# A two-layer attention and experts kernel: rows scattered straight to expert slots, maxima split into three bf16 parts, and new orders of the steps

## What was changed

It has five parts.

1. First attention, rows to slots: GpSimd instead of VectorE normalises the router's rows, into xnR (four buffers), and a second indirect DMA scatters them to xs_d at the slot of each token. SP's store to xn0_d is gone. Each expert's region in xs_d has 8192 + 128 slots; the rows behind the last filled slot of a region are written with zeros by SP after the counts are known.
2. First experts: no gathers. SP loads token numbers and rows of a tile, both by plain DMAs from the tile's start; GpSimd only scatters results. It no longer waits for the zeroing of c_d first.
3. First attention, VectorE: the counts start at the slot numbers, so adding them goes; the mask is made in one step straight from the integer index; the slot is found by a maximum straight into integers. The normalisation zS for the batch two ahead moves ahead of choose_a.
4. Second attention, maxima: VectorE splits the negated maxima into three parts, each read by its upper 16 bits as bf16. They are transposed by one bf16 product with a bf16 identity, and the 16 products with pickb (which now sums three rows) are bf16.
5. Second attention, orders: TensorE runs values_b ahead of the transposes; ScalarE copies xnT ahead of the inputs, and takes the router's exponentials behind the copy of vS; VectorE runs choose ahead of second_norm and leaves out three conversions; the mask sum stays late (masks).

VectorE in the first attention, before: from dest_a of one batch to the maxima of the next (names: posw, pos, dest_f and dest are the slot of each token, cst_i its number).

The diff, cut to its core:

```diff
@@ -185,7 +186,7 @@
-        ids = sb("ids", [P, TILES0], I32)
+        ids = denT[:, 0:TILES0].bitcast(I32)
...
+        xnR = big[:, 8704:8704 + 4 * P].rearrange("p (u d) -> p u d", d=P)
+        nm_part = [nm.rearrange("p (g k) -> p g k", g=NG)[:, :, 4 * k:4 * k + 4] for k in range(3)]
+        nm_up = nm.bitcast(BF16).rearrange("p (k o) -> p k o", o=2)[:, :, 1]
+        nm_upper = [nm_up.rearrange("p (g k) -> p g k", g=NG)[:, :, 4 * k:4 * k + 4] for k in range(2)]
...
@@ -482,18 +488,28 @@
+            sp.wait_ge(s_filled, 1)
+            for e in range(E0):
+                at = sp.value_load(filled_i[0:1, e:e + 1], min_val=0, max_val=E0 * REGION0)
+                n = 9 if e == E0 - 1 else 1
+                sp.dma_start(xs_d[bass.ds(at, n * P), :].rearrange("(p a) d -> p a d", a=n),
+                             zeros[:, :].unsqueeze(1).to_broadcast([P, n, P])).then_inc(s_pad, 16)
...
+            sp.wait_ge(s_pad, 16 * E0)
...
                 sp.dma_start(ids[:, j:j + 1], list0_d[bass.ds(at, P), :]).then_inc(s_ids[k], 16)
+                if positive(n := j + 1 - RING):
+                    sp.wait_ge(s_gt, n)
+                    sp.nop(nofuse=True)
+                sp.dma_start(xg[:, k, :], xs_d[bass.ds(at, P), :]).then_inc(s_ids[k], 16)
...
@@ -806,7 +825,7 @@
-                        last = mm(core[0:T, g, c * P:(c + 1) * P], pick[r, c, 0:T], nmT[r, :],
+                        last = mm(core[0:T, g, c * P:(c + 1) * P], pickb[r, c, 0:T], nm3T[r, :],
...
@@ -850,7 +869,7 @@
-                    tr(m0[:, 0:P], nm[:, :], ident).then_inc(s_nmt, 1)
+                    mm(m0[:, 0:P], nm_up, identb[:, :], start=True, stop=True).then_inc(s_nmt, 1)
...
@@ -1151,10 +1171,22 @@
+                    g_.indirect_dma_start(out=xs_d, out_offset=bass.IndirectOffsetOnAxis(
+                        ap=dest[:, t5.bs, 0:1], axis=0), in_=xnR[:, t5.batch % 4, :],
+                        in_offset=None).then_inc(s_sc[t5.bs], 16)
...
+                    normalise(xnR[:, t2.batch % 4, :], xres[:, t2.batch, :], st_n).then_inc(s_xn, 1)
...
@@ -1189,22 +1221,21 @@
-            experts(TILES0, 0, 6, xn0_d, y0_d, tile_rows, tile_rows, ids_there)
+            for j in range(TILES0):
+                if j == NB // 2 + 4:
+                    context_roots()
+                ids_there(j)
+                scatter(Unit(0, 0, RING, j), j % RING, y0_d, tile_rows(j))
...
@@ -1375,16 +1405,12 @@
-                v_.tensor_tensor(posw[:, 0:E0], pos[:, 0:E0], slot0, ALU.add)
-                after()
-                v_.tensor_tensor(pos[:, 0:E0], posw[:, 0:E0], mask_f[:, 0:E0], ALU.mult)
-                after()
-                v_.tensor_reduce(dest_f[:, 0:1], pos[:, 0:E0], AX.X, ALU.add)
-                after()
-                if positive(n := v.pair(16)):
+                v_.tensor_tensor(posw[:, 0:E0], pos[:, 0:E0], mask_b[:, 0:E0], ALU.mult)
+                if positive(n := v.pair(32)):
                     dve.wait_ge(s_sc[s], n)
                 v_.tensor_scalar(tokid[:, s:s + 1], tokid[:, s:s + 1], 2.0 * P, None, ALU.add)
-                copy(dest[:, s, 0:1], dest_f[:, 0:1]).then_inc(s_dest, 1)
+                after()
+                v_.tensor_reduce(dest[:, s, 0:1], posw[:, 0:E0], AX.X, ALU.max).then_inc(s_dest, 1)
...
@@ -1659,10 +1685,11 @@
-                v_.tensor_reduce(nm[:, :].rearrange("p (g k) -> p g k", g=NG)[:, :, 0:4],
-                                 core[:, :, 0:4 * T].rearrange("p g (c t) -> p g c t", c=4),
-                                 AX.X, ALU.max, negate=True).then_inc(s_nm, 1)
+                v_.tensor_reduce(nm_part[0], core[:, :, 0:4 * T].rearrange("p g (c t) -> p g c t", c=4),
+                                 AX.X, ALU.max, negate=True)
+                after()
+                v_.tensor_tensor(nm_part[1], nm_part[0], nm_upper[0], ALU.subtract)
+                after()
+                v_.tensor_tensor(nm_part[2], nm_part[1], nm_upper[1], ALU.subtract).then_inc(s_nm, 1)
...
```

More of the change, by code:

```diff
@@ L1157, in half_a @@
                     rstd(st_n, s_nadd, t2.n(1, 1)).then_inc(s_nrstd, 1)
+                    pool.wait_ge(s_nrstd, t2.n(1, 1))
+                    pool.nop(nofuse=True)
+                    if positive(n := t2.pair(32) - 32):
+                        pool.wait_ge(s_sc[t2.bs], n)
+                        pool.nop(nofuse=True)
+                    if positive(n := t2.n(1, -1)):
+                        pool.wait_ge(s_xnt, n)
+                        pool.nop(nofuse=True)
+                    normalise(xnR[:, t2.batch % 4, :], xres[:, t2.batch, :], st_n).then_inc(s_xn, 1)
             pipeline_a(pool, half_a)
@@ L1191, in experts @@
                 for j in range(n + lag):
-                    if base == 0 and j == NB // 2 + 4:
-                        context_roots()
                     if j < n:
@@ L1346, in _ @@
             dve.wait_ge(s_const, 48)
+            copy(count0[:, :], slot0)
+            copy(pickb[:, :, :], pick)
+            copy(identb[:, :], ident)
             copy(ltri[:, :], xx[:, :]).then_inc(s_made, 1)
@@ L1419, in half_a @@
                 u, t, t2, t3, t4, h2 = at(0), at(-1), at(-2), at(-3), at(-4), at(2)
-                if t3:
-                    dve.wait_ge(s_nrstd, t3.n(1, 1))
-                    if positive(n := t3.pair(16)):
-                        dve.wait_ge(s_xnd[t3.bs], n)
-                    normalise(xnS[:, t3.bs, :], xres[:, t3.batch, :], st_n).then_inc(s_xn, 1)
                 if u:
@@ L1432, in half_a @@
                     reciprocals_a(t)
+                if h2:
+                    dve.wait_ge(s_hrstd, h2.n(1, 1))
+                    if positive(n := h2.n(1, 0)):
+                        dve.wait_ge(s_ht, n)
+                    normalise(zS[:, :], xres[:, h2.batch, :], st_h).then_inc(s_z, 1)
                 if t4:
@@ L1438, in half_a @@
                         .then_inc(s_res, 1)
+                    if t3:
+                        dve.wait_ge(s_xn, t3.n(1, 1))
                     after()
                     norm_stats(st_n, xres[:, t2.batch, :], s_nvar)
[L1441 to L1445 removed]
                 if t:
@@ L1463, in _ @@
             after()
-            v_.tensor_scalar(nt_i[:, :], count0[0:1, :], float(P - 1), None, ALU.add)
+            copy(filled_i[:, :], count0[0:1, :]).then_inc(s_filled, 1)
+            v_.tensor_tensor(nt_f[:, :], count0[0:1, :], cst[0:1, 224:232], ALU.subtract)
+            after()
+            v_.tensor_scalar(nt_i[:, :], nt_f[:, :], float(P - 1), None, ALU.add)
             after()
@@ L1618, in choose, with masks @@
                 after()
[L1619 removed]
+                v_.tensor_tensor(oh4[:, :, :], iota64.unsqueeze(1).to_broadcast([P, TOPK, E1]),
+                                 i8[:, 0:TOPK].unsqueeze(2).to_broadcast([P, TOPK, E1]), ALU.is_equal)
+            def masks(v):
                 after()
[L1621 to L1626 removed]
+                v_.tensor_reduce(mask_b[:, :], oh4[:, :, :].rearrange("p k e -> p e k"), AX.X, ALU.max)\
+                    .then_inc(s_mask, 1)
             def positions(v):
@@ L1702, in half_b @@
                     first_norm(h2)
+                if t5 and t5.a:
+                    choose(t5)
                 if t6 and t6.a:
@@ L1708, in half_b @@
                     dve.wait_ge(s_nrstd, t3.gb(1, 1))
-                    dve.wait_ge(s_xnd[t3.bs], t3.pair(16) + 16 * (NB // 2))
+                    if positive(n := t3.pair(16)):
+                        dve.wait_ge(s_xnd[t3.bs], n)
                     normalise(xnS[:, t3.bs, :], xres[:, t3.batch, :], st_n).then_inc(s_xn, 1)
                 if t5 and t5.a:
-                    choose(t5)
+                    masks(t5)
                 if t:
```

101 lines of the change are left out of this document (43 added, 58 removed).

## The computation

```
x = x + xattn0(ln(x), ctx)      # 16 heads of 8, softmax over 120 context rows
x = x + experts0(ln(x))         # 8 experts of 512, one for each token (argmax of a router)
x = x + xattn1(ln(x), ctx)      # two blocks: 16 heads of 32, self (128 keys), then context (120 keys), each with an MLP
x = x + experts1(ln(x))         # 64 experts of 64, top 4 for each token, weighted, 128 slots each
```

## The kernel as it stood

| | us |
|---|---|
| median of three runs | 2693.37 |
| profiled execution, own time | 2692.71 |
| its span | 2691.0 |
| first attention | 0 to 576 |
| first experts | 590 to 786 |
| second attention | 786 to 2390 |
| second experts, final sum | 2390 to 2691 |

### One profiled run, no edit

How to read it: one execution, slowest core, us unless ns; L and a number is a source line. 1 busy time by engine, 2 the same in 40 slices (tenths; PEclk the granted TensorE clock), 3 DMA queues, 4 the chain that set the end, 5 groups by cost and what they waited for, 6 DMA issues and landing times. The chain is left out here.

```text
span 2691.0 us, 91904 instructions
## 1 busy us (share of the span) xinstructions
PE 2365.1 (88%) x33576; PEld 1821.1 (68%) x33576; DVE 2012.4 (75%) x6291; ACT 1605.7 (60%) x3346; POOL 1558.9 (58%) x2518
## 2 busy tenths in 40 slices
PE   6888888858768999999999999999999999975766
PEld 5666666647666777777777777777777777753544
DVE  4788888866454788888888888888888888754449
ACT  4556555624434777777777777777777777751110
POOL 1223333337753566666766676676667666646767
PEclk9999999979888999999999999999999999975555
DMA  6223111112110011100000000000000000001128
GB/s 138 65 65 104 50 41 43 42 29 52 42 36 5 7 40 40 38 8 9 9 6 9 8 8 6 8 8 8 7 8 9 8 6 8 5 5 32 48 89 264
DMA packets 129310, 95.31 MB, mean 35 GB/s; under 512 B 42367, under 2 KB 111697, under 8 KB 128482
## 3 DMA queue, kind: packets, MB, share of 16 engines
q1 hardware_dynamic: 109922, 72.53, 9.9%
q0 software_dynamic: 18944, 16.91, 2.4%
HBM read 51.59 MB, written 39.03 MB: 34 GB/s over the span
## 5 line engine op out<-in xcount | busy, mean ns | idle before, releaser
L1227 POOL DMA_INDIRECT list_d<-pay,dest x256 | 268.4, 1048 | 150.0 <-DVE dest L1328 79.6
L1128 POOL TENSOR_SCALAR st_h<-st_h 128x1 f32<-128x1 f32 x192 | 43.8, 228 | 505.0 <-DVE st_h L1334 496.9
L1663 DVE TENSOR_REDUCE rdx<-core 128x16 f32<-128x1920 f32 (+1 forms) x128 | 282.9, 2210 | 54.9 <-PE core L771 54.9
L1071 ACT ACTIVATE kbd<-core 128x1024 f32<-128x1024 f32 (+1 forms) x256 | 245.9, 1012 | 12.2 <-PE core L809 12.2
L804 PE MATMUL core<-qT,pTm 32*128 32x128 f32 (+1 forms) x4096 | 220.7, 285 | 0.4 <-ACT rdx L1057 0.4
L809 PE MATMUL core<-rdx,cst 32*128 32x128 f32 (+1 forms) x4096 | 207.9, 273 | 0.0
L771 PEld LDWEIGHTS core<-pTm,qT 32*128 32x128 f32 x4096 | 125.8, 186 | 98.2 <-issue 95.2
L804 PEld LDWEIGHTS core<-qT,pTm 32*128 32x128 f32 (+1 forms) x4096 | 162.4, 185 | 19.0 <-issue 10.5
L1088 ACT ACT_TABLE_LOAD x128 | 164.2, 1283 | 2.3
L809 PEld LDWEIGHTS core<-rdx,cst 32*128 32x128 f32 (+1 forms) x4096 | 163.6, 186 | 0.0
L1066 ACT ACT_TABLE_LOAD x124 | 159.1, 1283 | 2.2
(11 more groups left out here) (240 smaller groups left out, 7021.6 us busy)
## 6 DMA issues: line engine op xcount, KB each, us to landing
c_d<-zeros SPq DMA_DIRECT2D x64, 256.0 KB
big<-c_d SPq DMA_DIRECT2D x64, 256.0 KB, 3.5
xn_d<-xnS SPq DMA_DIRECT2D x128, 64.0 KB
big<-in_w SPq DMA_DIRECT2D x3, 2048.0 KB, 8.9
yb<-y_d SPq DMA_DIRECT2D x64, 64.0 KB, 1.9
list_d<-pay,dest POOLq DMA_INDIRECT x256, 2.2
out<-big SPq DMA_DIRECT2D x64, 64.0 KB
big<-in_w1T SPq DMA_DIRECT2D x4, 512.0 KB, 4.8
```

What stands on the lines that cost most here:

```text
L1071: af(pTb[0:u.T, 2 * k:2 * k + 2, :], core[0:u.T, 2 * k:2 * k + 2, :], ACT.Exp, scale=SCALE).then_inc(s_pexp, 1)
L1227: g_.indirect_dma_start(out=list1_d, out_offset=bass.IndirectOffsetOnAxis(ap=dest[:, v.bs, k:k + 1], axis=0), in_=pay[:, v.bs, k, :], in_o ...
L1663: v_.tensor_reduce(nm[:, :].rearrange("p (g k) -> p g k", g=NG)[:, :, 0:4], core[:, :, 0:4 * T].rearrange("p g (c t) -> p g c t", c=4), AX ...
```

## On the chip

Faster: a run takes 4.5% less time than it did.

The changed kernel takes 2570.26 us (median of 4 runs, 2565.64 to 2574.55) against 2693.72 us before: ratio 0.9546, 95% interval 0.9527 to 0.9565. The profiled execution is the longest of the four, 2574.55 us with a span of 2572.8; its span is 118.2 us shorter than that of before.

The account below looks back on a forecast made before the run. Bounds: VectorE in first attention, GpSimd's gather and scatter issue in first experts, TensorE in second attention, VectorE close behind. Terms -42 - 30 - 72 = -144 us took 2692.71 to 2549 us; range 2505 to 2605.

Parts of the forecast that it names:

- First attention, -42: First attention: 0.7 us saved per tile over 60 full tiles, -42 us; ends 0 and -65 us.
- VectorE's savings and the change of the bound: First attention: VectorE saves 1.11 us per tile, to 7.07; TensorE then decides at 7.45, without the late zS.
- The normalisation on GpSimd, counted at nothing: First attention: GpSimd's normalised rows might reach TensorE late, between 0 and 1.06 us; nothing was counted.
- the rival with GpSimd: First attention: GpSimd's new work blocks VectorE for 0.63 us per tile, 38 us; total 2587 us, chance 0.12.
- Start of the experts, +4: Start of first experts: SP's zero blocks must land before the first rows load; +4 us, range 0 to +8.
- Experts, -34: First experts: without gathers, 32 tiles at 2.30 us, 40 at 2.05, plus 6 make 162 instead of 196 us, -34.
- The stop of 11.4 us goes: First experts: TensorE's stop during GpSimd's context_roots disappears, as eight result buffers cover five or six tiles of missing scatters.
- Second attention, -72: Second attention: a half falls from 12.21 to 11.65 us, -0.56 x 128 = -72 us; ends 0 and -100.
- Narrow products as dear as wide ones: Second attention: bf16 products gain nothing, only 0.19 us per half stays, 24 us; total 2597 us, chance 0.11.
- serial products: Second attention: row groups run one after another, +0.74 us per half, total 2716, or about 2648 by the skill; chance 0.02.
- SyncE as the experts' bound: First experts: SP limits tiles at about 2.5 us, so only the stop goes; total 2571 us, chance 0.08.
- Late row scatters: First attention: row scatters land so late that VectorE waits before each destination; total 2820 us, chance 0.03.

Follow-up runs that it names:

- the eight profiles: Profiles of the changed kernel and seven follow-up kernels with the first attention unchanged; that stage ends between 527.7 and 539.4 us, median 532.
- The paced kernel: Changed kernel, but SyncE waits in each first-attention tile for the normalised rows three tiles before, spreading the zero stores and weight loads; 2551.6 us, ratio 0.948.
- the short exponential: Changed kernel, but ScalarE's second exponential per first-attention tile takes 120 instead of 480 columns from the ninth tile on; 2551.39 us, ratio 0.9494.
- the combined kernel: Changed kernel with zero stores spread over the first attention, context_roots four tiles earlier, and the pad behind the last expert's rows split; 2539.74 us, ratio 0.9444.

## Afterwards

### Why the prediction was nearly right, and where it failed

The time lies in the stated range, 21 us above the forecast. Point by point:

- **First attention, -42: wrong by 27**, or by 20 with the median of the eight profiles. The failed step is "SP stores no rows here any more, which costs and wins nothing: no one waits for it". Nobody waited for the store, but SyncE itself waited in it, and that wait was the clock for 16 MB of zeros and the weights behind it in program order. The paced kernel gets -32.7 us in this stage and is 18 us faster in all; by the median of the eight profiles the stage comes 22 us earlier instead of 14.5, and the pace brings 11. What is then left of the 42, some 9 us, is the tile (7.58 where 7.45 to 7.5 was expected: the stop in the score rows) and long tiles, which still add 19.5 us where they added 14 before; what causes those is open.
- **VectorE's savings and the change of the bound: right.** No wait for zS, and TensorE's round decides. This is read from the waits; no run undoes the parts of the change in this stage one by one. That TensorE's floor would hold a new stop, on ScalarE's exponential, was not seen; it is worth 0.19 us per tile by the short exponential.
- **The normalisation on GpSimd, counted at nothing: right, by 0.36 us.** The row of VectorE's zS normalisation went from 346 to 456 ns on average in that stage, where the rival with GpSimd had 0.63 us more for one instruction: in 23 of 36 tiles it takes about 0.53 us and ends with GpSimd's list scatter beside it, in twelve about 0.31, and seven of these lie wholly beside the same scatter. TensorE waits for no zS. The Trainium skill, "SBUF — State Buffer", section "SBUF: two separate sides", has a GpSimd instruction and one of VectorE in a two-port mode exclude each other for a whole instruction; the trace agrees in kind in the 23 tiles, with about 0.2 us as its size, and not in the seven, where both ran at once.
- **Start of the experts, +4: +7.7**, at the end of its range; 2 to 3 us of it is the landing of the eight spare blocks, by the combined kernel.
- **Experts, -34: -31.7, by two errors that cancel.** "The stop of 11.4 us goes" failed: 8.6 us of it stayed, since VectorE needed the roots' result and not only the buffers. The other tiles ran at TensorE's own 1.90 us, where 2.05 was taken.
- **Second attention, -72: -77.7, right in sum and half.** The bf16 block came out at 0.05 to 0.06 where 0.08 was estimated, the fp32 one beside it grew, and TensorE saved 0.13 per pair instead of 0.14; values_b was worth 0.30 instead of 0.19. The working treated the subtractions and the moved choice as terms to be added. They are not: without the moved choice the half would be 12.54, slower than before.
- **Rivals.** Narrow products as dear as wide ones, and serial products: no, 0.05 to 0.06 us per block. (The 2648 in the second of these leaves out the transposition that the sum beside it counts; the same working with it gives 2639.) SyncE as the experts' bound: no, 1.90 us per tile. Late row scatters: VectorE waits for one once, 2.7 us at the end of the stage.

### What to carry to other kernels

When an instruction that waits is removed from a queue, list what stood behind it: that wait may have been the only pace of transfers that nobody reads for a long time, and they will all go at once. Test an edit that loads one engine and an edit that unloads it together and apart; here bf16 maxima cost 0.53 us per half alone and saved 0.21 beside a moved instruction. And look into a group of matmuls whose code is the same but whose time has grown: a wait of some of its row groups counts as busy.

### What the runs showed of the hardware

- Row groups of small fp32 products keep their own pace beside each other: with two of four held back by 0.58 us, each pair still took about 1.07 us (409.29 to 410.37 and 409.87 to 410.94), and the 8 products 1.65 us instead of 1.11.
- A stop of TensorE costs more than itself. With the 2.76 us at 299 us the granted clock was 0.65 on average from 300 to 312 us, and 0.50, the level of 1.2 GHz, from 304 to 313; the tile lost 5.8 us:

```profile
300.00:312.00 12.00, 9.55 (x121) 7.20 (x125) 6.22 (x23) 4.46 (x12) 4.32 (x8) 0.65 0.04 7
```

- DMA packets of the kind "instruction" run beside the kernel's own, 256 packets and 4.19 MB on one queue in the changed kernel:

```profile
q8 instruction: 256, 4.19, 0.8%
```

That the stops named "issue" in the middle of a group are such packets coming late was argued from the paced stores, but it stays open. From 30 to 160 us that queue has 15 packets and 1.0% of the 16 engines' time in the changed kernel, 16 and 1.4% in the paced one: the packets took no longer while the DMA engines were crowded, and no run shows whether they came later.
